# Top-64 attention: marking scores ahead of the miss test, and one release of the marks per pair

### What does this kernel compute?

```python
x = x + _L1_attn_a_ref(_layernorm(x), ...)      # B=4, T=1024, H=16, HD=8, NKV=4

pre = jnp.einsum('bhqd,bhkd->bhqk', q, k) * scale + bias[None]
pre = jnp.where(causal, -jnp.inf, pre)
_, topk_idx = jax.lax.top_k(pre, 64)
sparse_mask = jnp.zeros((B, H, T, T), dtype=bool).at[bi, hi, ti, topk_idx].set(True)
att = jnp.where(causal[None, None] | ~sparse_mask, -jnp.inf, pre)
att = jax.nn.softmax(att, axis=-1)
y = jnp.einsum('bhqk,bhkd->bhqd', att, v)
```

### What was edited?

The marks are written in steps 8 to 10 instead of 9 to 11. VectorE's miss test comes behind the last mark, at the end of step 10, and TensorE's sum of the misses goes from step 9 to step 11. A mark counts up a new semaphore, `marked`, that only the test waits for; `pen_ready`, for which TensorE waits, is counted up once a pair, behind the test, and TensorE waits for it once a pair, ahead of the first transposed tile. The repair branch writes the pair's marks again.

```diff
         for u in range(STEPS):
-            if u == 9 and alive(s - 2):
+            if u == 11 and alive(s - 2):
                 nat_no["missed", s - 2] = len(nat_no)
...
                 mm(to, kh[:, of, c * P:(c + 1) * P], qh[:, of, q0:q1], start=True, stop=True)
+                if u == 0:
+                    pe.wait_ge(pen_ready, i + 1)
                 for r in range(q0 // P, q1 // P):
-                    pe.wait_ge(pen_ready, i * J + r + 1)
...
-                    if u == 9 and alive(s - 2):
+                    if u == 11 and alive(s - 2):
                         missed_of(s - 2)
...
                 if i >= BUFFERS and u == 0:
-                    dve.wait_ge(pen_ready, (i - BUFFERS + 1) * J)
+                    dve.wait_ge(pen_ready, i - BUFFERS + 1)
...
                 once(v.memset(kth[:], -3e29))
+                for r in range(J):
+                    once(v.tensor_scalar(tile(pen[i % 2], r), tile(score[i % BUFFERS], r), kth[:, r:r + 1], None, ALU.is_lt))
...
                 dve.wait_ge(nat_read, t + 1)
+                dve.wait_ge(marked, (i + 1) * J)
                 misses = dve.value_load(n_missed[0:1, 0:1], min_val=0, max_val=P * J)
                 with dve.If(misses > 0):
                     take_all(i)
-                link(v.memset(spare[:], 0.0))
+                v.memset(spare[:], 0.0).then_inc(pen_ready, 1)
...
                     v.tensor_scalar(tile(pen[i % 2], r), tile(score[i % BUFFERS], r), kth[:, r:r + 1], None,
-                                    ALU.is_lt).then_inc(pen_ready, 1)
+                                    ALU.is_lt).then_inc(marked, 1)
...
-                    if u == 8 and alive(old):
-                        check(old)
                     if u == 8 and alive(s - 1):
                         invert(s - 1, 2)
-                    if u > 8 and alive(old):
-                        mark_rest(old, range(3 * u - 27, min(3 * u - 24, J)))
+                    if 8 <= u < 11 and alive(old):
+                        mark_rest(old, range(3 * u - 24, min(3 * u - 21, J)))
+                    if u == 10 and alive(old):
+                        check(old)
```

More of the change, by code:

```diff
@@ L1522, in attend_topk @@
     chain, pool_chain, repair = S("chain"), S("pool_chain"), S("repair")
+    marked = S("marked")
     d = k.dram
```

### Where does the old version spend its time?

One profiled execution on the slowest core, in us unless ns is written; L12 is line 12 of the kernel. 1 busy time (PEld: TensorE's weight loads), 2 busy tenths in 40 slices (PEclk: granted clock), 3 DMA queues, 4 the chain that ended last, 5 costly groups with the idle time before them and its releaser, 6 DMA issues. The chain is left out here.

```text
span 4811.6 us, 56081 instructions
## 1 busy us (share of the span) xinstructions
PE 3094.9 (64%) x15053; PEld 1564.9 (33%) x15053; DVE 3218.8 (67%) x7537; ACT 2275.0 (47%) x5548; POOL 1570.7 (33%) x3722
## 2 busy tenths in 40 slices
PE   3544566666634435666666666666668648999868
PEld 2323232222223312333333343333342213444322
DVE  4667688797876767777777777777733366666432
ACT  1111434343311137777777787777732104555621
POOL 0000355373600016666666566666620000000000
PEclk8666788888867656666666666666665558999955
DMA  1000000000000010000000000000000022222000
GB/s 44 0 0 0 13 0 0 0 0 0 0 0 7 17 33 14 15 15 17 15 17 15 16 15 16 16 15 14 12 23 2 15 70 31 31 31 31 11 2 17
DMA packets 61250, 71.16 MB, mean 15 GB/s; under 512 B 30379, under 2 KB 33709, under 8 KB 60653
## 3 DMA queue, kind: packets, MB, share of 16 engines
q1 hardware_dynamic: 60880, 67.32, 6.5%
HBM read 52.05 MB, written 14.68 MB: 14 GB/s over the span
## 5 line engine op out<-in xcount | busy, mean ns | idle before, releaser
L1910 ACT ACTIVATE unused<-score,point 128x256 uint8<-128x256 f32 (+7 forms) x1152 | 682.1, 594 | 18.4 <-POOL point L1635 18.1
L1921 ACT ACTIVATE pT<-banks 128x512 f32<-128x512 f32 (+3 forms) x768 | 365.4, 477 | 374.5 <-PE banks L1716 373.8
L714 POOL TENSOR_TENSOR gain<-du,b_now 128x1024 f32<-128x1024 f32 x128 | 413.0, 3247 | 215.7 <-DVE state L767 133.6
L128 POOL TENSOR_TENSOR rstd<-vare,minus_half 128x8 f32<-128x8 f32 x38 | 62.3, 1639 | 1257.8 <-DVE vare L120 1257.8
L866 PE MATMUL banks<-seen,ident 128*128 128x512 f32 x512 | 310.7, 740 | 208.2 <-DVE seen L773 208.2
L1779 DVE TENSOR_SCALAR_CACHE_REDUCE score<-banks 128x256 f32<-128x256 f32 (+3 forms) x992 | 425.5, 451 | 17.9 <-PE banks L1686 15.4
L1647 POOL TENSOR_TENSOR below<-score,pen 128x256 f32<-128x256 f32 (+7 forms) x512 | 421.0, 845 | 36.9 <-DVE pen L1809 24.9
L767 DVE TENSOR_TENSOR_SCAN state<-decay,gain 128x1024 f32<-128x1024 f32 x128 | 406.9, 3217 | 24.6 <-POOL gain L714 12.0
L1399 DVE TENSOR_REDUCE best<-banks 128x1 f32<-128x512 f32 (+3 forms) x512 | 289.6, 588 | 195.2 <-PE banks L1304 97.7
L1420 ACT ACTIVATE pT<-banks 128x256 f32<-128x256 f32 (+7 forms) x512 | 325.5, 651 | 200.1 <-PE banks L1329 124.2
L1713 PE MATMUL banks<-qh,kh 86*128 86x512 bf16 (+3 forms) x768 | 325.1, 424 | 138.5 <-ACT rows L1930 100.8
(11 more groups left out here) (323 smaller groups left out, 6705.6 us busy)
## 6 DMA issues: line engine op xcount, KB each, us to landing
qh<-q_parts SPq DMA_DIRECT2D x576, 16.0 KB
kh<-k_parts SPq DMA_DIRECT2D x576, 16.0 KB
qh<-q_parts SPq DMA_DIRECT2D x144, 64.0 KB
kh<-k_parts SPq DMA_DIRECT2D x144, 64.0 KB
q_parts<-qs SPq DMA_DIRECT2D x8, 768.0 KB, 3.8
k_parts<-ks SPq DMA_DIRECT2D x4, 768.0 KB, 3.7
pair_sums<-sums_now SPq DMA_DIRECT2D x64, 36.0 KB, 1.5
sums<-pair_sums SPq DMA_DIRECT2D x1, 2304.0 KB, 9.9
```

The source lines that it names most:

```text
L714: nc.gpsimd.tensor_tensor(gain[:, c, :], du[:, c, :], b_now[:, slot, :], ALU.mult).then_inc(gain_ready, 1)
L1910: last = nc.scalar.activation(unused[:, at], score[i % BUFFERS][:, at], ACT.Sign, bias=bias[:, r:r + 1], accum_out=signs[:, i % CLASSES, r ...
L1921: nc.scalar.activation(pT[:, pT_at[u]:pT_at[u] + q1 - q0], slot(t)[:, 0:q1 - q0], ACT.Exp, scale=1.0 / SHRINK).then_inc(tile_read, 1)
```

### What were the times without the change?

| What | us |
|---|---|
| median of three runs | 4804.59 |
| profiled execution, own time | 4813.71 |
| profiled execution, span | 4811.6 |
| busy DVE, share of span | 3218.8 (67%) |
| busy PE, share of span | 3094.9 (64%) |
| busy ACT, share of span | 2275.0 (47%) |
| busy POOL, share of span | 1570.7 (33%) |
| `pen` marks, L1862, x512, busy | 236.9 |
| idle of VectorE before `spare`, L1857, the memset behind the branch, x64 | 182.3 |

### What was expected?

No engine fills the stage; VectorE comes nearest, and most of the rest is a loop of waits through the other engines. 4804.6 us less 90 us of VectorE's search waits gives about 4715 us, range 4650 to 4790 us.

### Did it help?

Run time went up by 2.4%.

The changed kernel takes 4917.1 us (median of four runs, 4912.6 to 4922.28) against 4805.66 us for the kernel before beside it. The ratio is 1.0238, 95% interval 1.0221 to 1.0256: it is slower by about 111 us. The profiled execution has a span of 4910.5 us, 98.9 us over the one before.

A forecast was written before the change was run, and what follows sets the result against it.

The forecast's parts named there:

- What bounds the kernel, no engine alone but VectorE's list with its waits: In the 1708 us stage no engine is full; VectorE comes nearest, 1434 us with the branch gap; the rest is mostly waits.
- The prediction's limit of the gain: In the stage, VectorE's floor of 1434 us and some 70 us of further short waits would allow 150 us at most.
- the forecast of 90 us: At VectorE's wait for GpSimd's part of the search, some 90 of 150 us were to vanish.
- The sum of misses no longer holds TensorE: Two steps further down TensorE's list, the sum (279 us of waits) lets two more score tiles and transposed tiles come first.
- the expected chain: TensorE's stand delays ScalarE's transposed tiles (346 us) and counts, then GpSimd, then VectorE's search (150 us).
- Beside VectorE's next tiles, which are already made: At the next slot's first transposed tile, release some 2 us later takes back part of ScalarE's gain, beside VectorE's ready tiles.
- the way to the slow side with 4840 us: Late release holds TensorE's first transposed tile and next scores; VectorE starves over a microsecond a slot beyond its gain; slower: 0.08.
- The idle gap behind the miss test's branch stays at its size: On VectorE behind the miss test's branch, the gap stays at about 174 us; the marks are only reordered.

### Why was the prediction wrong?

The kernel became slower by 2.4% (ratio 1.0238, interval 1.0221 to 1.0256), where 4715 us and a gain of 90 us were forecast. The main cause is the new place of the release of the marks, behind the miss test. VectorE has all eight marks written before it reads the register and branches; there it stands idle for 3.1 us on average (198.2 us over 64 pairs), and only after that does TensorE get the marks. With the release moved back ahead of the test, still once a pair and with the repair's own marks left out, the kernel took 4772.98 us, 0.5% less than the kernel before. With the same marks left out and the release behind the test it took 4905.76 us, 2.0% more. The place of one semaphore increment is worth about 122 us.

- **What bounds the kernel, no engine alone but VectorE's list with its waits: right.** The difference of 98.9 us between the two profiled spans is found in VectorE's idle time: 88 us more for scores (3.2 to 91.2 us) and 16 us more in the gap (182.3 to 198.2 us), less 7 us of shorter waits for GpSimd. The prediction's limit of the gain does not follow from its own terms: the stage of 1708 us less 1434 us and 70 us leaves 204 us, not 150 us. The 150 us are VectorE's waits for the search, and the forecast of 90 us does not rest on the difference.
- **The sum of misses no longer holds TensorE: right in its place, too large in its worth.** TensorE's wait for it fell by 207 us (279.2 to 72.0 us). The prediction expected some 90 us of VectorE's waits for the search to go with it. With a release for each mark ahead of the test, those waits fell by 43 us (161.8 to 118.5 us) and the kernel by 38 us (4764.11 against 4802.4 us). Even these 38 us are not the sum's alone, since in that run the marks also came earlier and ahead of the test. ScalarE's waits for transposed tiles fell there only from 373.8 to 321.9 us. Counted by step of the slot, ScalarE had waited 234 us before step 9 and now waited 3 us, but it waited 148 instead of 66 us before step 11 and 145 instead of 72 us before steps 0 to 2. Most of the stall moved along. GpSimd's waits for ScalarE's counts, the next link of the expected chain, did not fall (188.6 us before, 197.2 us there).
- **"Beside VectorE's next tiles, which are already made": this step failed.** The prediction saw that the first transposed tile would wait for all eight marks and the branch gap, put that at some 2 us, and took it to be hidden behind score tiles already made. Counted from the end of `find_kth`, in which VectorE gets the 64th scores, TensorE took a pair's first marks after 6.0 us in the kernel before and after 9.1 us in the changed one, on average over the 64 pairs. The delay is 3.1 us, not 2. TensorE's waits for marks went from 93.5 us to 276.4 us in the stage, 2.9 us more a pair, and only part of it was hidden: by the two runs above about 1.9 us a pair (122 us over 64 pairs) reached the time. TensorE works in order with three score banks, so it has only a few score tiles ahead. In one slot of the kernel after, TensorE stood from 2929.4 to 2933.7 us for them, and from 2.4 to 4.0 us after the release VectorE waited 1.57 us for a score tile. At the same time ScalarE stood 4.51 us before its first exponential and began its counts of signs that much later. VectorE starved at the start of the slot (its waits for score tiles rose from 3.2 to 91.2 us), which the prediction had named as the way to the slow side with 4840 us; that was too small. In the kernel before, a slot at the same place shows the first tile taking its four marks without a wait:

```profile
2928.73 0.39 PE L1716 MATMUL banks<-cancel,pen 128*128 128x128 bf16 x4
```

- **How many releases there are: not the cause by itself.** A single release for eight marks, placed before the test, took 0.3% more than one for each mark, with intervals that touch. The same single wait put into the kernel before, whose last mark comes behind the test's gap in step 11, took 4924.12 us, 2.6% more than the kernel before. There the first transposed tile used to go ahead with the marks of the first row blocks, and VectorE's wait for scores rose to 87.4 us just as in the changed kernel. Waiting once is cheap when the last mark is early and dear when it is late. The mean time from the end of `find_kth` to the first marks taken by TensorE orders the runs: 4.8 us with a release for each mark ahead of the test (4764 us), 5.6 us with one release ahead of it (4773 us), 6.0 us in the kernel before (4802 to 4810 us), 9.0 us in the changed kernel without the repair's own marks (4906 us), 9.1 us in the changed kernel (4917 us) and 9.5 us in the kernel before with the single wait (4924 us).
- **The idle gap behind the miss test's branch stays at its size: nearly.** It grew by 16 us (182.3 to 198.2 us). With the eight marks inside the repair branch left out and nothing else changed, it was 184.1 us and the kernel took 2.0% instead of 2.4% more than before.
- **Which engine passes the delay on: open in its shares.** With the score tiles moved ahead of the held tile in TensorE's list, VectorE's wait for scores fell to 10.8 us, yet the kernel still took 1.8% more than before, as VectorE's wait for the search rose by 67 us. That edit also moved the sum of misses one transposed tile up, and TensorE's wait for the sum rose again, so it is no clean test of the score tiles. With ScalarE's first counts of signs moved ahead of the first exponential the kernel took 1.5% more than before. Each brings back a part.

TensorE's hold also meets the clock. Windows of the kernel after around one slot boundary (start and end, length, busy us of PE, PEld, DVE, ACT and POOL, then the granted clock, DMA share, GB/s):

```profile
2925.00:2929.40 4.40, 1.63 (x13) 0.61 (x9) 4.37 (x16) 4.25 (x11) 0.79 (x3) 1.00 0.04 13
2929.40:2933.70 4.30, 0.00 (x1) 0.00 (x0) 0.79 (x4) 0.45 (x2) 2.30 (x11) 0.61 0.14 36
2933.70:2937.10 3.40, 3.39 (x18) 1.13 (x19) 2.13 (x14) 1.47 (x5) 1.00 (x7) 0.50 0.20 47
2937.10:2940.00 2.90, 2.00 (x18) 1.07 (x16) 2.39 (x15) 2.61 (x8) 1.05 (x2) 0.99 0.01 2
```

After 4.3 us without work the granted clock is 0.50, the 1.2 GHz level, for the 3.4 us in which TensorE has most to catch up, and it is 0.99, the 2.4 GHz level, after that. Eight matmuls of the weighing (the product of the exponentials and the values) took 1.88 us there, against 1.03 us at the same place of a slot of the kernel before, where the clock was 1.00. This adds to the delay of the score tile behind them; how much of the 122 us it is was not tried. It is not a clock that only the changed kernel has: in the kernel before, TensorE's long hold at the sum of misses (2914.0 to 2923.4 us) has 0.50 too, and the stage's mean was 0.67 before and 0.65 after. With the single release ahead of the test it was 0.65 as well, and that kernel was the faster one. The Trainium skill, page "TensorE: Matmul & The Clock Gate", section "What's actually happening", says that the throttled state is the default and activity lifts it, and the trace agrees with its 0.50 after the hold.

### What carries over to other kernels?

In a pipeline of in-order engines, a semaphore increment is worth as much care as an instruction: give data out as soon as it is written, and put nothing that makes the giver stand, above all a register read with a branch, between the write and the increment. If a rare repair must be able to take the data back, the release has to stand behind it; then work out first how much later the consumer gets the data, and how far ahead of its own readers it is. The runs with the early release leave out the repair's marks, so TensorE would use wrong marks wherever a search missed; they measure the cost and are no replacement. When a stall is taken off one engine, look for the next wait in the same list: here TensorE waited more than 200 us less at one place (300.1 to 84.5 us), and the kernel that kept this and released the marks early gained 38 us.

### What did the runs show of the hardware?

A branch that jumps over the repair costs VectorE far more than its few instructions. In the kernel before, VectorE's idle time from the copy of the sum, over the register read and the branch, to the next memset was 182.3 us over 64 pairs, 2.85 us on average. It has two sizes: 20 of the 64 gaps took 1.3 us and the other 44 took 3.3 to 3.9 us. It depends on the code jumped over: eight unexecuted instructions more made the total 198.2 us, with 15 short gaps (1.3 to 1.7 us) and 49 long ones (3.4 to 3.9 us). The Trainium skill, page "Runtime: NRT & Kernel Launch", section "Instruction fetch mechanics", says that a taken branch to an address outside the fetched window has to wait for the fetch of its target. The trace agrees: in its DMA records an instruction packet of 8 KB on queue 14 starts inside every one of the 44 and of the 49 long gaps, some 1.5 to 2.1 us after the gap begins, and in none of the short ones. In all, the profile pages count 270 instruction packets on that queue before and 274 after:

```profile
q14 instruction: 270, 2.20, 0.2%
q14 instruction: 274, 2.24, 0.2%
```

So the 16 us by which the gaps grew are mainly five more gaps with a fetch.
